# A binary convolution after a group normalization: the last affine piece waits for the next pair's packing, and normalization vectors are used behind the first statistics

### What does this kernel compute?

```python
# x: 64 x 128 x 56 x 56, f32; weight: 128 x 128 x 3 x 3
h = groupnorm(x, groups=32, eps=1e-5)        # no gain, no offset
h = sign(h)                                  # value of binary_activation
w = mean(|weight|, axis=(1, 2, 3)) * sign(weight)
y = conv2d(h, w, stride=1, padding=1)
inv = gamma * rsqrt(bn_var + 1e-5)
y = y * inv + (beta - bn_mean * inv)         # per output channel
out = x + y + groupnorm(x)                   # the layer adds its own input, too
```

### What does the change do?

On GpSimd, the second piece of the second image's affine step (`scale(n, 1)`, `q == JP - 1`) waits until the first half of the next pair is packed, except for the last pair. The computation of the batch normalization's vectors on GpSimd goes behind the spreading of the first pair's statistics. On VectorE, what reads these vectors (`wmean`, `oscale`) goes from ahead of the loop's work to its third pass, behind the statistics of that pass.

```diff
@@ gpsimd
-            pool.wait_ge(bn_loaded, 64)
-
-            chain(pool.tensor_scalar(bnvare[:, :], bn[:, 3:4], BN_EPS, None, ALU.add))
...
-            pool.wait_ge(bn_ready, 1)
+            def normalization():
+                pool.wait_ge(bn_loaded, 64)
+                chain(pool.tensor_scalar(bnvare[:, :], bn[:, 3:4], BN_EPS, None, ALU.add))
...
+                pool.wait_ge(bn_ready, 1)
@@ gpsimd
             def scale(n, h):
                 pool.wait_ge(signed, 2 * n + h + 1)
                 for q in range(JP):
+                    if h == 1 and q == JP - 1 and there(n + 1):
+
+                        pool.wait_ge(packed, PKN * (n + 1) + 1)
                     part = xt[n % NB][:, h, q * JN:(q + 1) * JN]
@@ gpsimd
             spread_out(0)
+            normalization()
             spread_out(1)
@@ vector
                     channel_tuples(n + 2)
+                if n == 0:
+                    normalization()
                 if there(n - 1):
                     finish_first(n - 1, 1)
```

More of the change, by code:

```diff
@@ L219, in _ @@
             chain(pool.memset(one[:, :], 1.0))
-            pool.wait_ge(bn_loaded, 64)
-            chain(pool.tensor_scalar(bnvare[:, :], bn[:, 3:4], BN_EPS, None, ALU.add))
[L223 to L227, removed]
-            pool.wait_ge(bn_ready, 1)
+            def normalization():
+                pool.wait_ge(bn_loaded, 64)
+                chain(pool.tensor_scalar(bnvare[:, :], bn[:, 3:4], BN_EPS, None, ALU.add))
+                chain(pool.tensor_tensor(bnr[:, :], bnvare[:, :], halfneg[:, 0:1], ALU.pow))
+                chain(pool.tensor_tensor(inv[:, :], bnr[:, :], bn[:, 0:1], ALU.mult))
+                chain(pool.tensor_tensor(minv[:, :], inv[:, :], bn[:, 2:3], ALU.mult))
+                chain(pool.tensor_tensor(obias[:, 0:1], bn[:, 1:2], minv[:, :], ALU.subtract))
+                pool.tensor_tensor(obias[:, 1:2], bn[:, 1:2], minv[:, :], ALU.subtract).then_inc(bn_ready, 1)
+                pool.wait_ge(bn_ready, 1)
             def parameters(n):
```

### What does the profiler show before the change?

The page is one execution under the profiler, slowest core; times in us unless marked ns, Lnnn a source line. Parts: engine busy times, 40 slices in busy tenths (PEclk is TensorE's granted clock), DMA queues, the critical chain, the costliest instruction groups (busy, mean ns, idle before and its releaser), DMA issues.

```text
span 540.4 us, 6683 instructions
## 1 busy us (share of the span) xinstructions
PE 486.6 (90%) x2313; PEld 405.0 (75%) x2313; DVE 499.5 (92%) x533; ACT 460.1 (85%) x260; POOL 375.9 (70%) x338
## 2 busy tenths in 40 slices
PE   0049999999999999999999999999999999999993
PEld 0048778888787778878777888787778888887882
DVE  1467999999999999999999999999999999999775
ACT  5498989999999999999999999999899898989620
POOL 1145867877777788777777887777778767676990
PEclk9999999999999999999999999999999999999997
DMA  8999396899999999999999999999999999997556
GB/s 297 427 428 420 163 370 288 330 401 415 419 411 422 383 423 401 423 420 418 422 396 424 397 421 404 422 428 393 427 389 424 403 424 426 409 398 305 240 206 271
DMA packets 28400, 206.54 MB, mean 382 GB/s; under 512 B 3664, under 2 KB 3664, under 8 KB 20176
## 3 DMA queue, kind: packets, MB, share of 16 engines
q1 hardware_dynamic: 27792, 206.12, 93.7%
q10 hardware_dynamic: 576, 0.00, 0.1%
HBM read 103.35 MB, written 102.76 MB: 381 GB/s over the span
## 4 chain that ended last, share of the span: by engine, by line
DVE 72%; issue 11%; PE 9%; DVEq 1%; ACT 0%
DVE xt L464 23%; DVE tuples L426 20%; DVE xt L456 19%; DVE pk L448 8%; PE conv L354 8%; DVE group L441 1%; PE conv L363 1%; DVEq L67 1%; ACT bot L307 0%; DVEq L462 0%; DVEq L446 0%; DVE chan L432 0%; PE small L341 0%; DVEq L454 0%; DVEq L439 0%
## 5 line engine op out<-in xcount | busy, mean ns | idle before, releaser
L354 PE MATMUL conv<-pk,wT 128*128 128x448 f32 x2016 | 461.4, 382 | 21.3 <-DVE xt L456 13.1
L354 PEld LDWEIGHTS conv<-pk,wT 128*128 128x128 f32 x2016 | 377.3, 190 | 77.0 <-issue 32.3
L246 POOL TENSOR_SCALAR xt<-xt,xscale,xbias 128x1568 f32<-128x1568 f32 x128 | 224.5, 1772 | 3.3
L298 ACT ACTIVATE s<-xt,group 128x3136 fp8e4<-128x3136 f32 x64 | 182.9, 2904 | 40.4 <-DVE group L441 40.4
L464 DVE SCALAR_TENSOR_TENSOR xt<-bot,oscale,xt 128x1792 f32<-128x1792 f16 x64 | 144.6, 2259 | 0.0
L456 DVE SCALAR_TENSOR_TENSOR xt<-conv,oscale,xt 128x1792 f32<-128x1792 f32 x64 | 116.0, 1813 | 10.1 <-PE conv L363 10.1
L448 DVE SCALAR_TENSOR_TENSOR pk<-s 128x1568 fp32r<-128x1568 fp8e4 x64 | 115.8, 1811 | 4.2 <-ACT s L298 4.2
L426 DVE BATCH_NORM_STATS2 tuples<-xt 128x6 f32<-128x448 f32 x224 | 119.3, 598 | 0.0
L307 ACT ACTIVATE bot<-conv 128x1792 f16<-128x1792 f32 x64 | 93.3, 1458 | 19.5 <-PE conv L354 19.5
L286 ACT ACTIVATE junk<-xt 128x3136 fp8e4<-128x3136 f32 x32 | 90.2, 2819 | 7.1 <-DMA xt<-in_x_dram 4.8
L254 POOL TENSOR_TENSOR spread<-chan,place 128x24 f32<-128x24 f32 x32 | 7.6, 239 | 126.1 <-issue 106.1
(11 more groups left out here) (38 smaller groups left out, 33.5 us busy)
## 6 DMA issues: line engine op xcount, KB each, us to landing
xt<-in_x_dram SPq DMA_DIRECT2D x64, 1568.0 KB, 15.6
out_dram<-xt SPq DMA_DIRECT2D x64, 896.0 KB, 8.3
out_dram<-xt SPq DMA_DIRECT2D x64, 672.0 KB, 10.1
xt<-in_L_conv_weight_dram SPq DMA_DIRECT2D x1, 576.0 KB, 4.6
bn<-in_L_conv_gamma_dram ACTq DMA_DIRECT2D x1, 0.5 KB, 4.8
bn<-in_L_conv_beta_dram ACTq DMA_DIRECT2D x1, 0.5 KB, 9.1
bn<-in_L_conv_bn_mean_dram ACTq DMA_DIRECT2D x1, 0.5 KB, 12.5
bn<-in_L_conv_bn_var_dram ACTq DMA_DIRECT2D x1, 0.5 KB, 15.8
```

The costliest lines, as they stand in the source:

```text
L246: pool.tensor_scalar(part, part, xscale[:, h:h + 1], xbias[:, h:h + 1], ALU.mult, ALU.add)\
L298: act.activation(s[:, h, :, :].rearrange("c h w -> c (h w)"), xt[n % NB][:, h, :], ACT.Sign, saturate=False, scale=-1.0, bias=group[n % 2] ...
L354: last = pe.matmul(conv[:, c, 0:CHUNK], wT[:, t, :], pk[n % 2][:, c * ROWS + ky:(c + 1) * ROWS + ky, kx:kx + W], start=(t == 0), stop=(t = ...
```

### How long did it take before?

| | before |
|---|---|
| time, median of three runs | 541.37 us (540.25 to 541.71) |
| the profiled execution: its own time / span of its profile | 542.23 / 540.4 us |
| busy, share of the span: VectorE (DVE) | 92% |
| TensorE (PE) | 90% |
| ScalarE (ACT) | 85% |
| GpSimd (POOL) | 70% |
| granted TensorE clock, mean | 0.995 |
| chain that ended last: VectorE / issue / TensorE | 72% / 11% / 9% |
| moved by DMA | 206.54 MB, mean 382 GB/s |
| GB/s in 40 equal slices: first / best | 297 / 428 |

### What did the forecast say?

The prediction took VectorE to bound the steady stage at 15.55 us per pair; 541.4 less 11 us (steady stage) and 6 us (start) gave 524.4, rounded to 525 us, range 514 to 534.

### What happened to the run time?

Run time went down by 2.4%.

| | before | after |
|---|---|---|
| time, median | 541.54 us (540.25 to 541.95, 4 runs) | 528.33 us (527.63 to 529.01, 4 runs) |
| the profiled execution: its own time / span | 542.23 / 540.4 us | 529.01 / 527.2 us |
| busy: VectorE / TensorE / ScalarE / GpSimd | 92 / 90 / 85 / 70% | 91 / 92 / 87 / 68% |
| chain that ended last: VectorE / DMA | 72% / 0% | 38% / 34% |
| mean DMA rate over the span | 382 GB/s | 392 GB/s |

The ratio is 0.976 (95% interval 0.9738 to 0.9782): 13.2 us faster.

The account below looks back on a forecast made before the run.

Parts of the forecast that it names:

- the stretched update of three chunks: VectorE's update of the second image's last three chunks: 2.55 us beside GpSimd's fourth affine piece, 1.61 clear; 0.94 us removable per pair.
- GpSimd's fourth piece: GpSimd's fourth affine piece of the second image, 1.65 us, to move behind the first packing, just fitting beside a PSUM update.
- the PSUM update: VectorE's update of 2.07 us behind the first packing; claimed to overlap with GpSimd's pieces and keep its price.
- displaced parameter operations: GpSimd's operations held through SBUF update and second packing; next three pieces start 1.1 us later, ending 0.5 us inside stretched update.
- a period of 15.15 us (424 GB/s): Steady stage: 6.42 MB per pair at 424 GB/s, just below the best slices' 428, so hardly more gain possible.
- The sum of the steady stage: Net gain over the loop's pairs: 0.4 us x 27 pairs = 11 us.
- The start: VectorE's 9.37 us wait for normalization vectors before its first statistics goes; first group mean 6.5 us earlier, 6 us counted.
- The limit named for it: At the start, ScalarE's mean of the second pair was to limit the first group mean's lead to about 6.5 us.
- The way it could have ended slower: Pieces still fully in the stretched update, SBUF update waiting 0.4 us per pair, early start lost: 552 us; chance slower 0.03.

### Why was the prediction right, and which step of it failed?

The forecast was 525 us, within 514 to 534; measured were 528.3. The main cause of the result: the change takes 6 us from the start and about 0.7 us from each pair's period, and the second gain ends when loads run late, after about ten pairs, because the transfers, in this order, can't follow. With a quarter of the stored bytes left out the changed kernel took 516.3 us, while the same cut moved the kernel before only from 541.5 to 540.4.

**That the stretched update of three chunks was waiting for GpSimd's fourth piece: right.** It fell from 2.54 to 1.63 us (1.73 with fewer bytes stored, where no load runs late); a fall by 0.94 was forecast. The kernel before with this wait alone took 534.0 us against 541.9. The Trainium skill, "SBUF — State Buffer", section "Who interferes with whom", says that a VectorE instruction with two SBUF inputs and a GpSimd instruction that reads SBUF exclude each other, and that one with at most one SBUF input, outside the two-port modes, does not contend. The trace agrees: beside the PSUM update both kept their prices (2.08 and 1.67 us).

**That displaced parameter operations push the next pieces into the update again, some 0.5 us deep, and leave only 0.4 us per pair: half right.** In every second pass it happened: ahead of the waits for loads the pieces ended 0.36 to 0.45 us inside the update. But here the overlap cost less than its length: before the change 1.15 us of it cost 0.94, now 0.45 cost 0.24. In the passes between, GpSimd got the first of its five operations through just as VectorE's SBUF update began, and the three pieces ended 0.20 us ahead of the next update of three chunks. So the engines gained 0.67 us per pair, not 0.4: with fewer bytes stored, and no waits for loads, the kernel before ran at 15.54 us per pair and the changed one at 14.87.

**That the transfers could follow a period of 15.15 us (424 GB/s), since the best slices reached 428: wrong.** This is the step that failed in its effect. The best of 40 slices is not a rate that lasts. The kernel's transfers by themselves, in the same order and without computation, ran at 423 GB/s, or 15.18 us per pair; beside the engines at 418. The engines' new pace asks for 6.42 MB / 14.87 us = 432. The pairs already loaded into the buffers covered the difference up to pair 9 (no run changed their number); from then on the period was 15.47 us, 0.06 better than before. The Trainium skill, "HBM Reference", section "Specifications (TRN2)", gives about 425 GB/s for a core that streams alone; the 423 measured agree.

**The sum of the steady stage** was forecast as 0.4 us x 27 pairs = 11 us and came out at 7.5 (6.1 in seven pairs, 1.4 in the next 21). Two errors worked against each other: the gain per pair was put too low, and that only the first pairs would keep it was not seen. That the total came within 3.3 us of the forecast is partly luck.

**The start: right.** Forecast were 6 to 6.5 us. The first group mean came 6.69 us earlier, and the third pair's first packing 6.28. The limit named for it, ScalarE's mean of the second pair, was not the one: GpSimd's spreading waited for VectorE's statistics and started at 18.19 us, while that mean lasted until about 20.6 and held up the signs behind it. With the moved vectors alone the kernel took 536.4 us, 5.4 less. They cost nothing in their new place: VectorE used them at 36.65 us without waiting.

**The way it could have ended slower** did not happen: the SBUF update behind the first packing, which now needs the moved piece, kept 2.08 us without idle time.

What stays open: why the transfers give 418 GB/s beside the engines and 423 alone, and whether another order of loads and stores would give more. By the profile TensorE, busy for all of the 360 us looked at when fewer bytes are stored, would be the next limit behind the transfers; no run tests that.

### What carries over to other kernels?

When an overlap that slows the bounding engine is removed, work out the rate that the new period asks of the transfers and compare it with a rate that lasts, best from a run of the transfers alone. With a deep buffer the gain first shows in full and then fades, so compare the period early and late in the run, not the total alone, and leave out a slow pair at the start. What is needed only at the first output should not stand ahead of the first statistics.

### What was not expected of the hardware?

The same bytes moved at different rates by how loads and stores were grouped and issued: at 418 GB/s (100 to 460 us) with four loads in every second pass, at 402 with two in every pass, though the DMA share was 1.01 in both. So a share of 1.01 doesn't say that the transfers ran at their best: the kernel before showed 1.01, too, at 412 GB/s without being limited by them. What makes the difference was not isolated.
